# GpSimd's chunk instructions on VectorE, an earlier value addition, mixes from PSUM, half a layer norm on ScalarE

### What does this kernel compute?

```python
x = x + time_mix(layernorm(x)) ; x = x + cross_attention(layernorm(x), ctx) ; x = x + ffn(layernorm(x))

def time_mix(x):                                   # C = 512 in, 1024 = H*HS inside
    mix = lambda e: e * previous(x) + (1 - e) * following(x)
    R, K, V = mix(EPS_R) @ Wr.T + br, mix(EPS_K) @ Wk.T + bk, mix(EPS_V) @ Wv.T + bv
    e  = exp(clip(-relu(time_decay) * t_rem + K, -20, 10))
    eu = exp(clip(U + K, -20, 10))
    A = shift(cumsum(e * V)) + eu * V
    B = shift(cumsum(e)) + eu
    return (sigmoid(R) * A / B) @ Wo.T + bo
```

### What does the change do?

- `below`, `above` and `y_remainder` of every chunk move from GpSimd to VectorE, `below` behind the previous chunk's `refine`, `y_remainder` between the product `ee` and the second scan, `above` behind that scan. Semaphores are merged to fit.
- GpSimd issues the value weights' adding DMA behind chunk 5, not chunk 6.
- A mix reads the following token from the PSUM bank of the transposes and the previous one from the copy in SBUF; the last token is copied by an instruction of its own, and the right margin's memset goes.
- Of the first layer norm, the token tiles 2 and 3 (of four) are normalised on ScalarE, with a bias that GpSimd computes; the small column instructions move behind the mixes, and `context_rest(3)` ahead of the normalisation.

```diff
 turn1:
-                pe.wait_ge(normed, SUB)
+                pe.wait_ge(normed, HALF)
+                pe.wait_ge(normed_a, HALF)
 ScalarE, behind the last key weight and ahead of wqx_hi:
+            def normalise_first(s):
+                act.wait_ge(mean_done, 2)
+                sc.activation(xn[:, s, :], x_sb[:, s, :], ACT.Identity, scale=rstd[:, s:s + 1],
+                              bias=nb[:, s:s + 1]).then_inc(normed_a, 1)
+            normalise_first(2)
+            normalise_first(3)
 mix:
-                ve.scalar_tensor_tensor(out=mixtmp[:, n % 4, :].rearrange("p (b t) -> p b t", b=BT),
-                                        in0=xtp[:, k, :, 2:T + 2], scalar=(1.0 - MIX[m]) / MIX[m],
-                                        in1=xtp[:, k, :, 0:T], op0=ALU.mult, op1=ALU.add).then_inc(mix_done, 1)
+                mixed = mixtmp[:, n % 4, :].rearrange("p (b t) -> p b t", b=BT)
+                ve.tensor_copy(mixed[:, :, T - 1:T], xtp[:, k, :, T - 1:T])
+                ve.scalar_tensor_tensor(out=mixed[:, :, 0:T - 1], in0=seqs(acc[k])[:, :, 1:T],
+                                        scalar=(1.0 - MIX[m]) / MIX[m], in1=xtp[:, k, :, 0:T - 1],
+                                        op0=ALU.mult, op1=ALU.add).then_inc(mix_done, 1)
 VectorE:
+            def below(c):
+                dve.wait_ge(eu_clip, c + 1)
+                dve.wait_ge(s_scan, 2 * c + 1)
+                s = ss[c % 2][:, :, 0:T]
+                ve.tensor_tensor(s, s, eu[:, :, :], ALU.add).then_inc(s_scan, 1)
+            def above(c):
+                dve.wait_ge(euv_done, c + 1)
+                dve.wait_ge(sv_scan, 2 * c + 1)
+                ve.tensor_tensor(sv[:, :, 0:T], sv[:, :, 0:T], euv[:, :, :], ALU.add).then_inc(sv_scan, 1)
+            def y_remainder(c):
+                dve.wait_ge(y_high, c + 1)
+                rest(y_lo[c % 2][:, :], flat(yy), y_hi[c % 2][:, :], y_rest)
 chunk:
                     quotient(c - 1)
                     refine(c - 1)
+                below(c)
...
                 ve.tensor_tensor(ee[:, :, 1:], vv[:, :, :], ee[:, :, 1:], ALU.mult).then_inc(ev_done, 1)
+                if c > 0:
+                    y_remainder(c - 1)
                 dve.wait_ge(ev_done, c + 1)
                 ve.tensor_tensor_scan(flat(sv), mask[:, :], flat(ee), 0.0, ALU.mult, ALU.add).then_inc(sv_scan, 1)
+                above(c)
 GpSimd:
+            pool.wait_ge(rstd_done, SUB)
+            gp.tensor_tensor(nb[:, 2:4], mv[:, 2:4, 0], rstd[:, 2:4], ALU.mult).then_inc(mean_done, 1)
+            pool.wait_ge(mean_done, 1)
+            gp.tensor_tensor(nb[:, 2:4], zeros[:, 2:4], nb[:, 2:4], ALU.subtract).then_inc(mean_done, 1)
...
             for c in range(HC):
-                below(c)
                 if c > 0:
-                    y_remainder(c - 1)
                     if c + 2 < HC:
                         kvr_add(c + 2)
-                above(c)
                 if c == 0:
                     kvr_add(2)
                 o_add(c)
-                if c == 6:
+                if c == 5:
                     value_weight_add()
```

More of the change, by code:

```diff
@@ L147, in decoder @@
         stats, mv, rstd = sb("stats", [P, SUB, 6]), sb("mv", [P, SUB, 2]), sb("rstd", [P, SUB])
+        zeros = sb("zeros", [P, SUB])
         mx, nb, rowsum, rinv = (sb(n, [P, SUB]) for n in ("mx", "nb", "rowsum", "rinv"))
@@ L183, in decoder @@
             sem(n) for n in ("st_done", "mv_done", "veps_done", "rstd_done", "normed"))
+        mean_done, normed_a, margins_set = sem("mean_done"), sem("normed_a"), sem("margins_set")
         turned1, turned2, turned3 = sem("turned1"), sem("turned2"), sem("turned3")
@@ L196, in decoder @@
             sem(n) for n in ("eu_exp", "e_exp", "r_exp", "v_left", "rc_done", "y_high"))
[L197 to L200, removed]
+        arg_done, eu_clip, e_clip, s_scan, euv_done, ev_done, sv_scan, d_done, y_done = (
+            sem(n) for n in ("arg_done", "eu_clip", "e_clip", "s_scan", "euv_done", "ev_done", "sv_scan",
+                             "d_done", "y_done"))
+        y_rest = sem("y_rest")
         xt2_high, xt2_rest, sc_done, sc_left, mx_done, nb_done, exp_done, pt_done, pt_high, pt_rest = (
@@ L540, in turn @@
                 for h in range(HALF):
-                    pe.wait_ge(normed, l * SUB + b * HALF + h + 1)
+                    pe.wait_ge(normed, (l - 1) * SUB + HALF + b * HALF + h + 1)
                     for k in range(KC):
@@ L728, in exp_u @@
                 if c > 0:
-                    act.wait_ge(b_done, c)
+                    act.wait_ge(s_scan, 2 * c)
                     act.wait_ge(euv_done, c)
@@ L751, in exp_r @@
                 if c > 0:
-                    act.wait_ge(d_done, c)
+                    act.wait_ge(d_done, 2 * c)
                 sc.activation(er[:, :, :], seqs(ring_bank(attn_group("r", c))), ACT.Exp, bias=nbr[:, c:c + 1],
@@ L756, in reciprocal @@
             def reciprocal(c):
-                act.wait_ge(d_done, c + 1)
-                act.wait_ge(consts_set, 3)
+                act.wait_ge(d_done, 2 * c + 2)
+                act.wait_ge(consts_set, 4)
                 if c > 0:
-                    act.wait_ge(y_done, c)
+                    act.wait_ge(y_done, 3 * c)
                 sc.activation(rc[:, :, :], ss[c % 2][:, :, 0:T], ACT.Ln, scale=2.0 ** -LN_SHIFT).then_inc(rc_done, 1)
@@ L766, in y_split @@
             def y_split(c):
-                act.wait_ge(y_done, c + 1)
+                act.wait_ge(y_done, 3 * c + 3)
                 if c >= 2:
@@ L993, in mix @@
                 dve.wait_ge(xt_left, k + 1)
-                if k % 2 == 0 and n < KC:
-                    dve.wait_ge(cols_set, 6 if k == 0 else 8)
+                if n in (0, KC // 2):
+                    dve.wait_ge(margins_set, 1 + (n > 0))
                 if n >= 4:
@@ L1039, in decayed @@
                                         op0=ALU.mult, op1=ALU.add).then_inc(arg_done, 1)
+            def below(c):
[10 more added lines that the diff above has]
+                rest(y_lo[c % 2][:, :], flat(yy), y_hi[c % 2][:, :], y_rest)
             def quotient(c):
                 dve.wait_ge(rc_done, 2 * c + 2)
-                dve.wait_ge(a_done, c + 1)
-                ve.tensor_tensor(sv[:, :, 0:T], rc[:, :, :], sv[:, :, 0:T], ALU.mult).then_inc(rd_done, 1)
-                ve.tensor_tensor(rc[:, :, :], rc[:, :, :], ss[c % 2][:, :, 0:T], ALU.mult).then_inc(rd_done, 1)
+                dve.wait_ge(sv_scan, 2 * c + 2)
+                ve.tensor_tensor(sv[:, :, 0:T], rc[:, :, :], sv[:, :, 0:T], ALU.mult).then_inc(y_done, 1)
+                ve.tensor_tensor(rc[:, :, :], rc[:, :, :], ss[c % 2][:, :, 0:T], ALU.mult).then_inc(y_done, 1)
             def refine(c):
-                dve.wait_ge(rd_done, 2 * c + 2)
+                dve.wait_ge(y_done, 3 * c + 2)
                 if c > 0:
@@ L1068, in chunk @@
                 if c > 0:
-                    dve.wait_ge(a_done, c)
+                    dve.wait_ge(sv_scan, 2 * c)
                 ve.tensor_tensor(euv[:, :, :], vv[:, :, :], eu[:, :, :], ALU.mult).then_inc(euv_done, 1)
-                dve.wait_ge(s_scan, c + 1)
+                dve.wait_ge(s_scan, 2 * c + 1)
                 ve.tensor_tensor(ee[:, :, 1:], vv[:, :, :], ee[:, :, 1:], ALU.mult).then_inc(ev_done, 1)
+                if c > 0:
+                    y_remainder(c - 1)
                 dve.wait_ge(ev_done, c + 1)
                 ve.tensor_tensor_scan(flat(sv), mask[:, :], flat(ee), 0.0, ALU.mult, ALU.add).then_inc(sv_scan, 1)
+                above(c)
                 dve.wait_ge(r_exp, c + 1)
-                ve.tensor_scalar(er[:, :, :], er[:, :, :], 1.0, SIG_CAP, ALU.add, ALU.min).then_inc(t_done, 1)
+                ve.tensor_scalar(er[:, :, :], er[:, :, :], 1.0, SIG_CAP, ALU.add, ALU.min).then_inc(d_done, 1)
                 if c == 0:
@@ L1083, in chunk @@
                     bias_side()
-                dve.wait_ge(t_done, c + 1)
-                dve.wait_ge(b_done, c + 1)
+                dve.wait_ge(d_done, 2 * c + 1)
+                dve.wait_ge(s_scan, 2 * c + 2)
                 d = ss[c % 2][:, :, 0:T]
@@ L1103, in residual1 @@
                 ve.tensor_tensor(x_sb[:, s, :], x_sb[:, s, :], acc[s][:, :], ALU.subtract).then_inc(res1, 1)
-            def y_remainder():
-                dve.wait_ge(y_high, HC)
-                rest(y_lo[(HC - 1) % 2][:, :], flat(yy), y_hi[(HC - 1) % 2][:, :], y_rest)
             def vo_remainder(j):
@@ L1216, in _ @@
             aggregate(0, (2, 3))
+            context_rest(3)
             normalise(0, (0, 1))
[L1218 to L1229, removed]
             dve.wait_ge(turned1, 1)
-            margins(slice(0, KC // 2))
+            ve.memset(xtp[:, 0:KC // 2, :, 0:1], 0.0).then_inc(margins_set, 1)
             mix(0)
@@ L1236, in _ @@
                 key_remainder(j)
-            margins(slice(KC // 2, KC))
+            ve.memset(xtp[:, KC // 2:KC, :, 0:1], 0.0).then_inc(margins_set, 1)
             for n in range(2, 3 * KC):
```

(10 more changed lines are left out.)

### What did one profiled run look like?

How to read it: one execution, slowest core, us unless ns; L and a number is a source line. 1 busy time by engine, 2 the same in 40 slices (tenths; PEclk the granted TensorE clock), 3 DMA queues, 4 the chain that set the end, 5 groups by cost and what they waited for, 6 DMA issues and landing times.

```text
span 236.5 us, 2815 instructions; the slowest of 8 cores (227.6 to 236.5 us)
## 1 busy us (share of the span) xinstructions
PE 206.5 (87%) x935; PEld 169.0 (71%) x935; DVE 186.9 (79%) x263; ACT 141.3 (60%) x255; POOL 98.5 (42%) x97
## 2 busy tenths in 40 slices
PE   5773999671999999999999993499999999989994
PEld 3552987540787888888878882388787988879884
DVE  1266999986679999989898999737974869886975
ACT  3232777655686767686868676237495455337550
POOL 0054955780326464636454455501330232824500
PEclk9798699999598898899899999599999999999999
DMA  4798960008864989993878509991099509000103
GB/s 75 208 283 174 304 239 0 3 0 205 327 116 101 236 189 281 265 182 56 254 148 179 129 9 237 344 191 22 0 212 212 114 0 177 0 0 3 44 0 137
DMA packets 11022, 33.44 MB, mean 141 GB/s; under 512 B 1536, under 2 KB 2816, under 8 KB 9728
## 3 DMA queue, kind: packets, MB, share of 16 engines
q0 software_dynamic: 2880, 12.85, 29.2%
q1 hardware_dynamic: 8128, 20.42, 28.2%
HBM read 32.21 MB, written 1.05 MB: 141 GB/s over the span
## 4 chain that ended last, share of the span: by engine, by line
PE 29%; DVE 26%; ACT 16%; DMA 12%; issue 8%; SPq 5%; POOL 2%; DVEq 0%; ACTq 0%; POOLq 0%
PE bank L393 8%; PE bank L394 8%; PE bank L395 8%; DMA wvx_lo<-in_xwv_t 5%; DVE rc L1045 4%; DMA mu_sb<-in_mu 4%; DVE mixtmp L1000 4%; DMA ring_raw<-in_w_kvr 3%; ACT ring_lo L691 3%; DVE sv L1074 2%; ACT ee L739 2%; DVE ee L1037 2%; DVE sv L1044 2%; SPq L303 2%; PE bank L449 2%
## 5 line engine op out<-in xcount | busy, mean ns | idle before, releaser
L1371 POOL TENSOR_TENSOR ss<-ss,eu 128x512 f32<-128x512 f32 x8 | 12.6, 1573 | 29.5 <-DVE ss L1062 29.5
L393 PE MATMUL bank<-mix_k_hi,ring_hi 128*128 128x512 f32 x32 | 14.2, 443 | 6.1 <-DMA ring_lo<-in_w_kvr 5.2
L691 ACT ACTIVATE ring_lo<-ring_raw 128x512 fp32r<-128x512 f32 x29 | 17.9, 618 | 0.0
L1334 POOL TENSOR_TENSOR y_lo<-yy,y_hi 128x512 fp32r<-128x512 f32 x7 | 11.3, 1608 | 14.1 <-ACT y_hi L677 14.1
L1074 DVE TENSOR_TENSOR_SCAN sv<-mask,ee 128x514 f32<-128x514 f32 x8 | 16.6, 2078 | 0.3
L1000 DVE SCALAR_TENSOR_TENSOR mixtmp<-xtp 128x512 f32<-128x512 f32 x12 | 16.4, 1396 | 0.4 <-ACT xtp L683 0.3
L704 ACT ACTIVATE ring_hi<-ring_raw 128x512 fp32r<-128x512 f32 x21 | 13.0, 618 | 3.9 <-DMA ring_raw<-in_w_kvr 3.9
L393 PE MATMUL bank<-mix_r_hi,ring_hi 128*128 128x512 f32 x32 | 13.2, 411 | 1.8 <-issue 1.6
L393 PE MATMUL bank<-mix_v_hi,ring_hi 128*128 128x512 f32 x32 | 13.2, 413 | 1.3 <-issue 1.3
L1354 POOL TENSOR_TENSOR rstd<-mv,eps 128x1 f32<-128x1 f32 (+1 forms) x10 | 2.8, 282 | 26.5 <-DVE mv L978 25.6
L394 PE MATMUL bank<-mix_k_lo,ring_hi 128*128 128x512 f32 x32 | 13.7, 427 | 0.0
(11 more groups left out here) (209 smaller groups left out, 715.5 us busy)
## 6 DMA issues: line engine op xcount, KB each, us to landing
ring_raw<-in_w_kvr SPq DMA_DIRECT2D x7, 768.0 KB, 8.0
ring_lo<-in_w_kvr POOLq DMA_DIRECT2D x7, 768.0 KB, 8.4
ring_raw<-in_wo_t SPq DMA_DIRECT2D x8, 256.0 KB, 4.4
ring_lo<-in_wo_t POOLq DMA_DIRECT2D x8, 256.0 KB, 7.3
ctx_raw<-in_ctx_t SPq DMA_DIRECT2D x4, 256.0 KB, 9.6
x_sb<-in_x SPq DMA_DIRECT2D x2, 512.0 KB, 9.2
wqx_raw<-in_xwq SPq DMA_DIRECT2D x4, 256.0 KB, 9.8
wvx_raw<-in_xwv_t SPq DMA_DIRECT2D x1, 1024.0 KB, 8.4
```

What stands on the lines that cost most here:

```text
L393: te.matmul(dst, ah, bh, start=first, stop=False)
L691: sc.activation(dst, src, ACT.Copy, scale=-1.0).then_inc(done, 1)
L1334: gp.tensor_tensor(dst, src, rounded(hi), ALU.subtract).then_inc(done, 1)
L1371: gp.tensor_tensor(s, s, eu[:, :, :], ALU.add).then_inc(b_done, 1)
```

### How fast was the old version?

| what | value |
|---|---|
| time, median of 3 runs | 240.99 us (239.44 to 241.69) |
| the profiled execution's own time | 238.36 us |
| its span, slowest core (7) | 236.5 us |
| spans of cores 0 to 7 | 227.6, 235.4, 235.8, 233.8, 233.9, 230.6, 234.1, 236.5 us |
| granted TensorE clock, median of dies 0 and 1 | 0.875 and 0.933 |
| busy on core 7: PE, DVE, ACT, POOL | 206.5, 186.9, 141.3, 98.5 us |

### What did the forecast say?

The prediction took TensorE to set the chunks' pace, so the chunk part gave 0 us; 3.5 us on every core plus the value addition put 4.5 us on the slowest core: 241.0 - 4.5 = 236.5 us, between 231.5 and 240.5 us.

### What happened to the run time?

The edit saved 5.4% of the run time.

| | before | changed |
|---|---|---|
| time, median | 240.22 us (4 runs) | 227.91 us (4 runs) |
| ratio, 95% interval | | 0.9462 (0.937 to 0.9554) |
| the profiled execution's own time, its span | 238.36, 236.5 us (core 7) | 228.60, 226.8 us (core 0) |
| spans of cores 0 to 7 | 227.6 to 236.5 us | 226.8, 218.9, 222.0, 218.1, 218.2, 222.6, 218.3, 223.1 us |
| mean granted clock of the cores | 0.855 to 0.944 | 0.955 to 0.984 |

The change made the kernel 5.4% faster. The changed kernel also had executions of 241.27 and 234.96 us, in which some cores ran at 0.81 to 0.86 of the clock; the ratio leaves them out. The profiled execution of the kernel before is none of the four in the first row, and for those four no clock is on record.

The account below looks back on a forecast made before the run.

Parts of the forecast that it names:

- That TensorE sets the pace in the chunks, so that a lighter VectorE is worth 0 us: In the chunks, TensorE works almost without a gap and hides VectorE's saving of 0.7 us a chunk: 0 us gained.
- The same step on core 2, at a clock of 0.81: In core 2's chunks too, TensorE sets the pace and a lighter VectorE gives 0 us; no clock was named.
- The prediction's 236.5 us: Forecast time of the whole changed kernel: 241.0 less 4.5 us; faster by over 1% was given 0.78.
- The prediction's rival, that a TensorE that idles less would be granted a lower clock and eat the gain: Whole kernel: a lower granted clock ends it near 240 us; no chance of its own, within 1% had 0.16.
- That VectorE's instructions shrink where they overlapped GpSimd: In the chunks, second scan, second quotient and last product shrink 2.8 us against 2.0 us taken over: 0.7 us a chunk lighter.
- That the mixes end 3.5 us sooner: At the mixes, with one operand from PSUM, chunk 1's weight addition comes 4 to 5 us earlier; together 3.5 us on every core.
- 1 us for twelve small copies: At the mixes, the cost of the added copies, taken off about 8 us of VectorE's time saved.
- That the value addition removes the wait of 6.8 us: Issued a chunk earlier, it ends core 7's value-weight wait of 6.8 us; core 2 gains nothing and becomes slowest, 0.7 us below.
- That the first layer norm ends about 1 us later: In the first layer norm, ScalarE normalises behind its last key weight, so it ends about 1 us later.
- The sum: Of 3.5 us on every core and the value addition, 4.5 us reach the slowest core: 241.0 - 4.5 = 236.5 us.
- That VectorE would become the limit, near 250 us, if nothing shrank: In eight chunks VectorE has 2.0 us more each; most of 16 us shows, less 4 us; slower by over 1% had 0.06.

### Why was the prediction right and wrong?

The main cause of the measured 5.4%: three instructions a chunk left GpSimd, and with them VectorE's chunk became shorter, where VectorE and not TensorE set the chunks' pace. GpSimd's additions had stretched VectorE's own instructions; without them VectorE's work fell from 11.10 to 9.89 us a chunk, though it took over three instructions, and the chunk from 12.25 us (12.6 on the cores at a clock of 0.81) to 11.15 us. From the first to the last chunk start that is 6.5 of the 12.5 us by which the mean span of the cores fell (84.4 to 77.9 us). Nearly all of the rest, 5.6 us, lies behind the last chunk start (96.9 to 91.3 us): there TensorE's wait for the value weights, 5.6 to 7.6 us on four cores, is gone, and its clock was full; how the two share in it was not parted. The part in the chunks shows in full only at a full clock, as below. With a third of TensorE's chunk matmuls left out, on another chip, the kernel before still took 12.25 us a chunk and saved 1.1 us in all, while the changed kernel took 11.15 us: 5.9 us less from the first to the last chunk start, and 13.8 us in all.

- **That TensorE sets the pace in the chunks, so that a lighter VectorE is worth 0 us: wrong, and the step that failed.** It was read from TensorE working almost without a gap. It did, but it was catching up: on core 7 at least 150 matmuls started in three of VectorE's periods, where three chunks have 144. At full clock they start 0.227 us apart, 48 take 10.9 us; at core 7's mean spacing of 0.245 us they take 11.8 us, and its chunk took 12.25. The trace had the sign: VectorE's chunk starts were 12.25 us apart on core 7 whether the clock was 0.86 or 0.96, and of the 1.15 us a chunk that it was idle (12.25 less 11.10), 0.55 and 0.45 us were waits for ScalarE's exponentials. On core 7 the chunks gave 5.9 us, not 0.
- **The same step on core 2, at a clock of 0.81: right there.** 48 matmuls 0.263 us apart take 12.6 us, and the chunk took 12.60. Compared once more, on another chip, the changed kernel also had 12.60 us in chunks at 0.81, and was 2.2% faster (0.9778, 0.964 to 0.9915) instead of 5.4%. The prediction's 236.5 us, 1.9% below the kernel before, is close to that, but by another sum, which is luck; and its range ended at 231.5 us, over the executions in which the clock was full.
- **The clock.** In the changed kernel's first trace all eight cores had 0.99 or 1.00 over the 140 us from 80 us on. In the second, 0.81 to 0.96 from the third chunk start to the last, with the same program. So it is not the change's doing. It decides what the change is worth: at 1.00 TensorE needs 10.9 us a chunk and leaves VectorE's 11.15 to show, at 0.81 it needs 12.6 and hides them. In the second trace the first and the last chunk start were 83.5 us apart as a mean of the cores, 77.9 in the first. The kernel before, at 12.25, could hardly use a better clock: of the executions that the ratios count, those with mean clocks of 0.94 to 0.97 on all cores took 239.1 to 242.3 us, those on another chip with 0.87 to 0.94 took 237.9 to 241.2 us. The prediction's rival, that a TensorE that idles less would be granted a lower clock and eat the gain, had the right lever; but where the clock was low it was as low for the kernel before. Whether chips differ, or one chip at different times, was not tested: the later comparisons ran on three chips, and the first one's is not on record. The Trainium skill, "TensorE: Matmul & The Clock Gate", Part 1, tells of a limiter that holds a whole die at 13/16 of 2.4 GHz under dense matmuls of several of its cores. The 0.81 agrees, as a third value beside 1.2 and 2.4 GHz; the eight cores at 0.99 or 1.00 over 140 us of the same matmuls do not.
- **That VectorE's instructions shrink where they overlapped GpSimd: right, and larger than put down.** Forecast 0.7 us net a chunk, measured 1.2 (11.10 to 9.89); the last product, taken at its mean of 1.38 us, had 1.66 us in these chunks. With GpSimd given idle subtractions in the changed kernel, which VectorE never waits for, three of VectorE's instructions went from 0.69 to 1.53 us and more, the chunk to 13.03 us, and the time to 1.3% over the kernel before. The Trainium skill, "GPSIMD Engine Reference", section 1, says that the two engines share SBUF interfaces, with contention for VectorE instructions that have two SBUF inputs or run in a two-port mode. The trace agrees: the mixes with one input in PSUM kept 0.68 us throughout.
- **That the mixes end 3.5 us sooner: wrong.** Alone they gave 0.65% (0.2 to 1.1%), 1.1 us by the medians. The mix did shrink to 0.68 us, but "1 us for twelve small copies" was 8.7 us, so that mixes and copies kept VectorE busy for 16.8 us on core 0, no less than the 16.4 us of the old mixes on core 7, and TensorE's wait for chunk 1's weights stayed (5.2 us before, 5.3 after, on core 7). The 128x2 copy reads and writes SBUF, and is held up beside GpSimd as the old mix was. One of the copies and its neighbour, and then GpSimd at the same time:

```profile
37.77 1.25 DVE L1011 COPY mixtmp<-xtp 128x2 f32<-128x2 f32 x1
38.94 0.68 DVE L1012 SCALAR_TENSOR_TENSOR mixtmp<-bank,xtp 128x510 f32<-128x510 f32 x1
```

```profile
37.26 1.74 POOL L1354 TENSOR_TENSOR ring_lo<-ring_raw,ring_hi 128x512 fp32r<-128x512 f32 x1
```

  The copy of two columns ends when GpSimd's instruction does, at 39.0 us.
- **That the value addition removes the wait of 6.8 us: right for core 7, but its size was wrong.** About 1 us of it was let through to the slowest core. Issued a chunk earlier and nothing else, it gave 1.1%, 3.0 us by the medians. Yet with only the three instructions moved to VectorE the wait was gone as well, since GpSimd then reached the DMA 6.0 us into chunk 6, not 11.7; that kernel took 233.13 us beside 238.12. In the whole change the two overlap.
- **That the first layer norm ends about 1 us later: right.** TensorE's wait for its last tile was 4.0 us as a mean of the cores, against 2.7 us before.
- **The sum.** 3.5 us from the mixes and 0.7 us from the value addition make 4.2 us, where 4.5 were taken off. Neither term had its size, and the chunks' term was missing.
- **That VectorE would become the limit, near 250 us, if nothing shrank: half of it was already so.** VectorE was the limit before on cores 4 to 7, whose clock was over 0.81 most of the time.

### What carries over to other kernels?

Don't take the pace from an engine's busy share, TensorE's above all, nor from the lack of gaps, since an engine that is catching up has none either: take the period of a repeated stage, and compare it with each engine's work in it plus the waits on its own chain; the engine whose sum fits at every clock sets it. In these traces an elementwise instruction on GpSimd cost more than its own time: it held up the VectorE instructions with two SBUF inputs that ran into it (0.69 to 1.53 us), and even a two-column copy (0.15 to 1.25 us), so "free" work there can be dearer than the same work on VectorE. And a kernel whose stage lies near two limits, here 11.15 us for VectorE and 10.9 to 12.6 us for TensorE, has another ratio at another clock, here 0.946 and 0.978: look at the granted clock of both sides before a gain is named.

### What was not expected of the hardware?

- A VectorE copy of 128x2 float32 took 0.15 us alone and up to 1.25 us beside GpSimd.
- The same program was granted 1.00 in the chunks in one comparison and 0.81 to 0.96 in another, and took 227.9 and 234.5 us.
- With a third of the chunk matmuls left out TensorE's clock was not higher but lower: 0.82 to 0.92 as the cores' means in the profiled execution, against 0.94 to 0.97 in most runs of the whole kernel beside it. On core 6, which had 0.81, TensorE stood still from 112.8 to 116.5 us; windows of 1 us show 0.81 up to 115 us, 0.50 (the 1.2 GHz level) from 116 to 122 us, with matmuls 0.43 us apart instead of 0.26, and 0.81 again from 123 us.
